# A state layer with eight of sixteen states read out on TensorE, and its products, taps, tanh and gate in another order

**Profiler page.** The page is one execution under the profiler, slowest core; times in us unless marked ns, Lnnn a source line. Parts: engine busy times, 40 slices in busy tenths (PEclk is TensorE's granted clock), DMA queues, the critical chain, the costliest instruction groups (busy, mean ns, idle before and its releaser), DMA issues.

```text
span 391.7 us, 9630 instructions; the slowest of 8 cores (389.4 to 391.7 us)
## 1 busy us (share of the span) xinstructions
PE 354.3 (90%) x3718; PEld 247.2 (63%) x3718; DVE 295.6 (75%) x516; ACT 263.0 (67%) x610; POOL 92.9 (24%) x109
## 2 busy tenths in 40 slices
PE   2677897899999999999969999886999999999997
PEld 0356555566776766689635766454666676776687
DVE  4965879876899876653688999779876998877542
ACT  1145327888889889721586888048788988988711
POOL 3131220000000393000059999000000000591000
PEclk9989989999999999999978999999999999999999
DMA  5700000300000000000053300000300000000000
GB/s 135 182 0 2 0 3 2 55 1 2 3 2 2 3 3 2 0 3 2 2 158 115 109 0 2 0 2 2 55 2 2 3 2 2 2 3 2 0 3 28
DMA packets 18668, 8.73 MB, mean 22 GB/s; under 512 B 11632, under 2 KB 17328, under 8 KB 18624
## 3 DMA queue, kind: packets, MB, share of 16 engines
q1 hardware_dynamic: 16624, 7.40, 7.6%
q10 hardware_dynamic: 2000, 0.72, 0.7%
HBM read 7.30 MB, written 0.82 MB: 21 GB/s over the span
## 4 chain that ended last, share of the span: by engine, by line
PE 71%; DVE 14%; ACT 5%; issue 5%; POOL 3%; DMA 1%; SPq 0%; DVEq 0%; ACTq 0%; POOLq 0%
PE ps L712 15%; PE ps L681 14%; PE ps L699 8%; PE ps L726 6%; PE ps L664 4%; PE ps L837 4%; PE ps L810 4%; POOL arena L489 2%; PE ps L957 2%; PE ps L843 2%; PE ps L950 2%; PE ps L722 2%; DVE arena L1439 1%; ACT arena L1226 1%; PE ps L777 1%
## 5 line engine op out<-in xcount | busy, mean ns | idle before, releaser
L1253 DVE TENSOR_REDUCE nmax<-ps 128x2 f32<-128x1024 f32 x64 | 78.3, 1223 | 29.7 <-PE ps L681 29.2
L1033 ACT ACTIVATE prob<-ps,nmax 128x512 f32<-128x512 f32 x128 | 87.6, 694 | 3.0 <-DVE nmax L1253 2.7
L568 POOL TENSOR_TENSOR arena<-chosen_o,token_of 128x512 f32<-128x512 f32 x32 | 32.9, 1076 | 162.3 <-DVE chosen_o L1340 162.3
L681 PE MATMUL ps<-qk 64*128 64x512 f32 x384 | 61.8, 426 | 2.2 <-ACT prob L1033 1.2
L712 PE MATMUL ps<-probT,v_sb 128*64 128x256 f32 x512 | 62.3, 385 | 0.0
L273 DVE COPY probT<-ps 128x512 f32<-128x512 f32 x64 | 43.6, 681 | 6.9 <-PE ps L699 6.9
L699 PEld LDWEIGHTS ps<-ident,prob 64*128 64x128 f32 x1024 | 41.5, 138 | 11.1 <-issue 3.1
L681 PEld LDWEIGHTS ps<-qk 64*128 64x128 f32 x384 | 31.1, 184 | 27.4 <-issue 12.6
L1200 ACT ACTIVATE probT<-ps 128x512 f32<-128x512 f32 x64 | 38.6, 603 | 13.9 <-PE ps L699 13.8
L712 PEld LDWEIGHTS ps<-probT,v_sb 128*64 128x64 f32 x512 | 34.3, 136 | 15.9 <-issue 0.3
L699 PE MATMUL ps<-ident,prob 64*128 64x64 f32 x1024 | 42.5, 222 | 0.8 <-issue 0.8
(11 more groups left out here) (215 smaller groups left out, 568.5 us busy)
## 6 DMA issues: line engine op xcount, KB each, us to landing
region_c<-rows_d SPq DMA_DIRECT2D x6, 512.0 KB, 6.4
region_c<-in_L_ffn_Wq_dram SPq DMA_DIRECT2D x1, 512.0 KB, 12.5
region_c<-in_L_ffn_Wk_dram SPq DMA_DIRECT2D x1, 512.0 KB, 13.6
gates_d<-gate_o SPq DMA_DIRECT2D x2, 256.0 KB, 3.1
chosen_o<-gates_d SPq DMA_DIRECT2D x2, 256.0 KB, 4.4
region_c<-rows_d SPq DMA_DIRECT2D x2, 256.0 KB, 6.1
x_main<-in_L_attn_x_dram SPq DMA_DIRECT2D x2, 128.0 KB, 3.7
region_c<-in_L_ffn_Wv_dram ACTq DMA_DIRECT2D x1, 256.0 KB, 6.9
```

The costliest lines, as they stand in the source:

```text
L568: pool.tensor_tensor(diag_o[:, b * GB:(b + 1) * GB, o], per_token.rearrange("p g (t e) -> p g t e", t=1).broadcast_to([P, GB, TM, E]), tok ...
L681: ins = pe.matmul(ps[:, SB + 2 * w % 4 + o, :], qk[o * DH:(o + 1) * DH, p % 2, 0, l, j * P:(j + 1) * P], qk[o * DH:(o + 1) * DH, p % 2, 1, ...
L1033: act.activation(prob[:, v % NB, :], ps[:, SB + v % 4, :], ACT.Exp, bias=nmax[:, p, j, o:o + 1], accum_out=den[:, p, j, o:o + 1]).then_inc ...
L1253: dve.tensor_reduce(nmax[:, p, j, :], ps[:, SB + 2 * w % 4:SB + 2 * w % 4 + 2, :], X, ALU.max, negate=True).then_inc(sem("row_max"), 1)
```

**Old kernel.**

- median of 3 runs: 394.08 us (393.14 to 395.12)
- the profiled execution: 393.39 us, its span 391.7 us (slowest core)
- granted TensorE clock, mean of each core: 0.982 to 0.991
- VectorE, scans (L1439): 32 of 1208 ns
- ScalarE, decays (L1042): 32 of 692 ns
- GpSimd, drives (L489): 28 of 1297 ns on region_c, 3 more on the first rows
- scans, first and last start: 200.4 and 246.4 us

**Task.**

```python
xz = layernorm(x) @ W_in
x_branch, z_branch = split(xz)                    # 256 channels each
x_conv = silu(causal_conv4(x_branch) + conv_b)
dt_low, Bm, Cm = split(x_conv @ W_x)              # 64, 16, 16
dt = maximum(sigmoid(dt_low @ W_dt + b_dt) * (DT_MAX - DT_MIN) + DT_MIN, 1e-4)
A = -exp(A_log)                                   # 256 x 16
for t in tokens:                                  # 512
    h = exp(dt_t[:, None] * A) * h + (dt_t * x_t)[:, None] * B_t[None, :]
    y_t = sum(h * C_t, axis=-1)                   # over the 16 states
y = (y + x_conv * D_param) * silu(z_branch)
x = x + y @ W_out
```

**Patch.** The list of turned states goes from seven odd ones to (1, 3, 5, 7, 8, 10, 12, 14), with the diagonals made at steps 2n + 1 and 2n + 2. The products of D and x_conv are issued first in TensorE's part of the scan, before the waits for the bank of C's first row. Tanh and step size of half 0 are done in two halves of the tokens, the first from a bank of its own (`m_step`). The taps of both token halves run in a row on VectorE, with all the silus behind them. The gate takes channel half 0 when its sum is ready, then half 1 in two halves of the tokens. `m_cols` moves to another bank.

```diff
@@ -114,9 +114,9 @@
         UN = NS * HALVES
         ROWS = P - RANK
         NSC, NDC, NBR = 8, 2, 8
-        TURNED = (1, 3, 5, 7, 9, 11, 13)
+        TURNED = (1, 3, 5, 7, 8, 10, 12, 14)
         PLAIN = tuple(n for n in range(NS) if n not in TURNED)
-        DIAG_AT = {4 * k + 3 + part: (k, part) for k in range(len(TURNED)) for part in range(2)}
+        DIAG_AT = {HALVES * n + 1 + part: (k, part) for k, n in enumerate(TURNED) for part in range(2)}
         Z_SILU_AFTER = {12: (0, 0), 15: (0, 1), 18: (1, 0), 21: (1, 1)}
         ROWS_BY_DMA = ((2, 3), (3, 4), (4, 6), (6, 8), (8, 10), (10, 12), (12, 14), (14, 16))
         TOP_PARTS = 6
@@ -163,7 +163,7 @@
             + [(END + (2, 4, 6, 8)[c], "omix", c) for c in range(J)]
             + [(END + (4, 6, 8, 9)[j], "out_rows", j) for j in range(J)],
             "mamba": [(-4, "m_norm", 0), (6, "m_norm", 1)] + [(-3 + c, "m_in", c) for c in range(HALVES)] + [((7, 8, 9, 22)[c], "m_xz", c) for c in range(2 * HALVES)]
-            + [((10, 14)[c], "m_dbl", c) for c in range(2)] + [(21, "m_cols", 0)] + [(17 + 2 * c, "m_dt", c) for c in range(HALVES)] + [(25, "m_out", 0), (27, "m_out", 1)],
+            + [((10, 14)[c], "m_dbl", c) for c in range(2)] + [(21, "m_cols", 0), (16, "m_step", 0)] + [(17 + 2 * c, "m_dt", c) for c in range(HALVES)] + [(25, "m_out", 0), (27, "m_out", 1)],
         }
         IN_STEP = {"vmix": 0, "vturn": 1, "den_turn": 1.5, "att": 2, "mix_turn": 3.2, "pq": 3.4, "pk": 3.5, "att_turn": 4, "omix": 5, "out_rows": 6}
         AT = {(what, c): u for pieces in PIECES.values() for u, what, c in pieces}
@@ -187,7 +187,7 @@
         LEAD_BANK |= {("pq", p): TB for p in range(2)} | {("pk", p): TB + 1 for p in range(2)}
         LEAD_BANK |= {(what, c): (EB, EB + 1, SB + 2, SB + 1)[c] for what in ("value", "value_turn") for c in range(4)}
         LEAD_BANK |= {("vmix", c): EB + c % 2 for c in range(NMIX)}
-        MAMBA_BANK = {("m_norm", 0): 4, ("m_norm", 1): 3, ("m_dbl", 0): 1, ("m_dbl", 1): 2, ("m_cols", 0): 0, ("m_dt", 0): EB, ("m_dt", 1): EB + 1,
+        MAMBA_BANK = {("m_norm", 0): 4, ("m_norm", 1): 3, ("m_dbl", 0): 1, ("m_dbl", 1): 2, ("m_cols", 0): 2, ("m_step", 0): 3, ("m_dt", 0): EB, ("m_dt", 1): EB + 1,
                       ("m_out", 0): EB, ("m_out", 1): EB + 1}
         MAMBA_BANK |= {("m_in", c): EB + c for c in range(HALVES)}
         MAMBA_BANK |= {("m_xz", c): (0, TB + 1, TB, TB + 1)[c] for c in range(2 * HALVES)}
@@ -482,7 +482,7 @@
         def drive(eng, v, done):
 
             n, h = divmod(v, HALVES)
-            eng.wait_ge(sem("dtx"), h + 1)
+            eng.wait_ge(sem("dtx"), h + 2)
             wait_row(eng, n)
             if v >= NSC:
                 eng.wait_ge(sem("summed"), v - NSC + 1)
@@ -629,7 +629,7 @@
                                 if u == M_NORM_AT[h][1]:
                                     layer_norm_power(pool, "m_ln", mb, n, h)
                             if u == SCAN_AT:
-                                pool.wait_ge(sem("dtx"), HALVES)
+                                pool.wait_ge(sem("dtx"), HALVES + 1)
                                 for v in range(UN):
                                     if v not in DVE_DRIVES:
                                         drive(pool, v, sem("drive_pool"))
@@ -855,9 +855,12 @@
                         ins = inner_product(bank, c)
                     elif what == "m_cols":
                         pe.wait_ge(sem("dt_low"), 2)
+                        pe.wait_ge(sem("b_rows"), 1)
                         for j in range(J):
                             ins = pe.transpose(bank[:, j * ROWS:(j + 1) * ROWS], mb["dbl"][RANK:, j * P:(j + 1) * P],
                                                ident[RANK:, RANK:])
+                    elif what == "m_step":
+                        ins = step_product(bank, c, 0)
                     elif what == "m_dt":
                         ins = step_product(bank, c, 1)
                     elif what in ("f_z", "f_norm"):
@@ -909,7 +912,7 @@
                                                 fb["val"][:, j_, :], start=(j_ == 0), stop=(j_ == j))
                     else:
                         assert what == "m_out"
-                        pe.wait_ge(sem("y_gated"), c + 1)
+                        pe.wait_ge(sem("y_gated"), c + 2)
                         for m, j in enumerate(range(J)[half_of(c)]):
                             for h in range(HALVES):
                                 ins = pe.matmul(bank[:, m * D:(m + 1) * D], mb["y"][:, h, j * P:(j + 1) * P],
@@ -933,8 +936,10 @@
 
                     c = turned_steps(v)
                     pe.wait_ge(sem("state"), v + 1)
-                    if c < 2:
-                        pe.wait_ge(sem("b_rows"), c + 1)
+                    if c == 0:
+                        wait_taken(pe, "m_cols", 0, 0)
+                    elif c == 1:
+                        pe.wait_ge(sem("b_rows"), 2)
                     else:
                         pe.wait_ge(sem("stateT"), c - 1)
                     turn_tiles(ps[:, RB + c % 2, :], [mb["scan"][:, v % NSC, j * P:(j + 1) * P] for j in range(J)]).then_inc(
@@ -970,12 +975,11 @@
 
                 def scan_phase():
 
+                    pe.wait_ge(sem("D_diag"), 1)
+                    for h in range(HALVES):
+                        pe.matmul(ps[:, YB + h, :], mb["D_diag"][:, h, :], mb["conv"][:, h, :], start=True, stop=False)
                     wait_taken(pe, "m_xz", 2, 0)
                     c_row(0)
-                    pe.wait_ge(sem("D_diag"), 1)
-                    wait_taken(pe, "m_cols", 0, 0)
-                    for h in range(HALVES):
-                        pe.matmul(ps[:, YB + h, :], mb["D_diag"][:, h, :], mb["conv"][:, h, :], start=True, stop=False)
                     for v in range(UN + 1):
                         if v < UN and v // HALVES in TURNED:
                             turn_state(v)
@@ -1010,14 +1014,14 @@
                         pe.wait_ge(sem("row_pick"), 1)
                         b_row(0)
                     if g == MAMBA_AT + AT["m_dt", 1] + 1:
+                        wait_taken(pe, "m_step", 0, 0)
                         b_row(1)
                     if ("mamba", 0, SCAN_AT) in live(g):
                         scan_phase()
                     if g == MAMBA_AT + AT["m_xz", 0]:
                         first_tokens("m_xz", 2)
                     if g == MAMBA_AT + AT["m_dt", 0]:
-                        for c in range(HALVES):
-                            first_tokens("m_dt", c)
+                        first_tokens("m_dt", 1)
                     for kind, _, u in live(g):
                         warm_up(WARM[kind].get(u, 0))
                     for k, what, c, n in at_step.get(g, ()):
@@ -1036,7 +1040,7 @@
                 def decay_of(v):
 
                     n, h = divmod(v, HALVES)
-                    act.wait_ge(sem("dt"), h + 1)
+                    act.wait_ge(sem("dt"), h + 2)
                     if v >= NDC:
                         act.wait_ge(sem("state"), v - NDC + 1)
                     act.activation(mb["decay"][:, v % NDC, :], mb["th"][:, h, :], ACT.Exp,
@@ -1139,9 +1143,10 @@
                     elif what == "m_xz":
                         act.activation(mb["zs"][:, c - HALVES, :], bank, ACT.Copy)
                         ins = act.activation(mb["y"][:, c - HALVES, :], bank, ACT.Tanh, scale=0.5)
-                    elif what == "m_dt":
+                    elif what in ("m_step", "m_dt"):
                         act.wait_ge(sem("conv_silu"), 2 * HALVES)
-                        ins = act.activation(mb["th"][:, c, :], bank, ACT.Tanh, bias=b_dt_h[:, c:c + 1], scale=0.5)
+                        tokens = slice(0, S) if c == 1 else tokens_of(int(what == "m_dt"))
+                        ins = act.activation(mb["th"][:, c, tokens], bank[:, tokens], ACT.Tanh, bias=b_dt_h[:, c:c + 1], scale=0.5)
                     elif what in ("w_qk", "w_lo"):
                         ins = act.activation((WqT, WkT_)[c // 2][:, 0 if what == "w_qk" else 1, w_pairs(c), :],
                                              bank.rearrange("p (a c) -> p a c", c=P), ACT.Copy, scale=w_scale[c // 2])
@@ -1225,9 +1230,8 @@
                                     act.wait_ge(sem("masks"), 3 + E)
                                     act.activation(out_, in_, ACT.Copy, scale=mine).then_inc(sem("diag_v_act"), 1)
                         if kind == "mamba":
-                            if u == 7:
+                            if u == 8:
                                 conv_tanh(0, 0)
-                            if u == 8:
                                 conv_tanh(1, 0)
                             if u == 9:
                                 conv_tanh(0, 1)
@@ -1421,16 +1425,17 @@
 
                     dve.scalar_tensor_tensor(out=x_, in0=th, scalar=1.0, in1=x_, op0=ALU.add, op1=ALU.mult).then_inc(sem(done), 1)
 
-                def step_size(h):
-                    dt = mb["th"][:, h, :]
```

(39 more changed lines are left out.)

**Forecast.** It took VectorE's chain of 32 scans and 18 reads, in a state layer that runs alone, as the bound. Terms 1.2 + 1.1 + 0.6 + 0.2 + 0.4 - 0.9 = 2.6 us took 394.1 to 391.4 us, range 390.0 to 393.3.

**Effect.** Run time stayed within half a per cent, down by 0.26%.

The kernel took 392.98 us (median of 17 runs, 391.55 to 394.06) against 394.0 us before (17 runs). The ratio is 0.9974 with a 95% interval of 0.9962 to 0.9986, so about 1.0 us less, between 0.55 and 1.5 us. The forecast was 2.6 us less. The ratios leave out runs in which one die ran slower (one of the 17 before, at 415.42 us). The profiled execution took 392.71 us, its slowest core (core 1) a span of 391.0 us.

The account below looks back on a forecast made before the run.

Parts of the forecast that it names:

- the taps in a row: Ahead of the scan: second taps no longer wait 0.4 us for ScalarE, one more silu stands behind them; 0.2 us less.
- the tanh in halves: Ahead of the scan: step sizes begin before the second half is there, GpSimd's drives start earlier; about 0.6 us less.
- the eighth turned state: In the scan: turning eight states leaves 16 reads on VectorE instead of 18; 2 x 0.58 = 1.2 us less.
- moving the products of D: Head of the scan: issued ahead, the 3.75 us of products fill idle time and VectorE's wait goes; about 1.1 us less.
- the gate: Behind the scan: half of the gate runs during its 1.48 us wait for the last sum; 0.4 us less.
- GpSimd nearly level: In the scan: a VectorE that gains 2 us would wait for GpSimd's drive, giving back some 0.3 us.
- a lead of 0.36 us: In the scan: GpSimd's drive begun at 231.81 ended 0.36 us ahead of the scan that uses it.
- The net of 0.3: In the scan: the eighth turned state's 1.2 us, less 0.6 for ScalarE's stall and 0.3 for GpSimd.
- The stall behind states 7 and 8: In the scan: four scans without a read take 4.6 us, ScalarE's work some 6.5; a stall of about 0.6 us.
- The strongest counter-case: In the scan: PE and ScalarE fall behind, late sums hold back drives, 3 to 4 us stall; 395 us; slower: 0.04.

**Why the prediction was wrong.**

**The main cause.** The forecast was 2.6 us less and the kernel took 1.0 us less. On five of the eight cores the state layer went from 73.5 to 72.4 us, 1.1 us. Of this 0.66 came ahead of the scan, from the taps in a row and the tanh in halves (22.4 to 21.7 us from the layer's beginning to the first scan), and 0.48 from the scan (47.0 to 46.5 us), all of it the eighth turned state's. The forecast counted 1.1 us more for moving the products of D, and with them put back alone the scan took the same 46.5 us on every core; and it counted 0.4 us for the gate, whose gain the eighth turned state took back. On the other three cores the layer lost 1.9 to 2.1 us. (The forecast also says 391.4 us where 394.1 less 2.6 gives 391.5.)

**The place of D's products: forecast 1.1 us, nothing on most cores.** This is the step that failed: the forecast took the products, 3.75 us on TensorE at the head of the scan, for the cause of VectorE's idle 1.11 us before a scan, and counted that idle time as won by issuing them sooner. It was read on core 7, the slowest. On core 1 of the same run the same idle time is 0.16 us. Busy time in stretches of 2 or 4 us, with the granted clock behind the five engines (then DMA share and GB/s), core 7 before:

```profile
202.00:204.00 2.00, 1.34 (x2) 0.84 (x3) 2.00 (x3) 2.00 (x6) 2.00 (x2) 0.50 0.95 315
204.00:206.00 2.00, 2.00 (x3) 0.67 (x2) 2.00 (x3) 1.82 (x6) 2.00 (x3) 0.50 1.01 354
206.00:208.00 2.00, 2.00 (x3) 0.34 (x1) 2.00 (x3) 0.85 (x2) 2.00 (x3) 0.50 0.58 221
```

Core 1 before:

```profile
198.00:202.00 4.00, 1.20 (x5) 0.46 (x3) 3.66 (x6) 3.40 (x7) 1.42 (x2) 1.00 0.25 48
202.00:204.00 2.00, 1.23 (x2) 0.71 (x3) 2.00 (x3) 2.00 (x5) 2.00 (x2) 0.73 0.99 281
204.00:206.00 2.00, 2.00 (x3) 0.66 (x2) 2.00 (x3) 1.82 (x6) 2.00 (x3) 0.50 1.02 399
206.00:208.00 2.00, 2.00 (x7) 0.79 (x6) 2.00 (x3) 0.97 (x2) 2.00 (x3) 0.92 0.67 272
```

Core 1 after:

```profile
198.00:202.00 4.00, 3.50 (x16) 1.91 (x15) 3.83 (x8) 4.00 (x8) 0.89 (x1) 1.00 0.19 46
202.00:204.00 2.00, 0.69 (x2) 0.18 (x1) 1.76 (x3) 1.82 (x5) 2.00 (x3) 1.00 0.60 184
```

Core 7 after, a core whose clock fell too:

```profile
204.00:206.00 2.00, 2.00 (x3) 0.50 (x3) 2.00 (x3) 1.83 (x5) 2.00 (x3) 0.54 0.99 363
206.00:208.00 2.00, 2.00 (x7) 1.24 (x7) 2.00 (x3) 1.49 (x4) 2.00 (x2) 0.60 0.93 381
```

Before, TensorE was busy for 1.20 of the 4 us from 198 to 202 on core 1, and the granted clock then fell to 0.50, that is 1.2 of 2.4 GHz; a pass of the products took 1.06 us instead of 0.59. This happened on all eight cores. What differs is when it began and ended: on core 1 the clock was down from 2.4 to 5.8 us after the first scan began, on core 7 from 1.1 to 7.9, and cores 0 and 4 were like core 7. By the Trainium skill, "TensorE: Matmul & The Clock Gate", Part 1: The HAM clock gate, the clock is binary, at half or full rate; the trace agrees, with stretches at 0.50 and 1.00 and values between only where a change falls inside one. The first sums behind the products took 1.91 us on core 7 and, by the timeline of core 1 before, 1.09 us there, with VectorE's idle time below it:

```profile
206.20 1.09 PE L957 MATMUL ps<-arena,ident 128*128 128x512 f32 x2
...
209.55 1.22 DVE L1439 TENSOR_TENSOR_SCAN arena<-ps,arena 128x512 f32<-128x512 f32 x1 [0.16 <-ACT ps L1042]
```

These sums ended 6.8 us after the first scan began on core 1 and 7.8 us on core 7; the idle time differs by 0.95 us as well (1.11 and 0.16), and the scan by 0.8 to 1.0 us (47.0 us on the five cores, 47.8 to 48.0 on the three).

In the kernel after TensorE is busy for 3.50 of those 4 us. The clock stays at 1.00 through D's products on all eight cores; on four of them it falls later, 3.5 to 5.1 us after the first scan began, and their scan is no longer than that of the others (46.5 us).

With the products of D put back alone in the changed kernel, the scan took 46.5 us on all eight cores, though the clock fell on seven. So the place is worth nothing where the drop is short and GpSimd covers it. The long drop cost 0.8 to 1.0 us of scan, on three cores of the profiled run before and on none after. It also stood on one core of the kernel before with GpSimd's silu products moved behind its last drive, where the scan took 47.9 us and 46.6 to 46.8 on the other seven. That the new place of the products is what removed it is not shown, since with them put back no core had it either; the taps and the tanh changed TensorE's work ahead of them as well (on core 0 it was busy for 1.75 of the 4 us ahead of them with the products put back, and for 0.49 before). The slowest core sets the time, so part of the 1.0 us may be this; how often the long drop comes was not measured.

**What covered it was GpSimd.** The forecast took VectorE's scans and reads for the chain, called GpSimd nearly level, and gave it 0.3 us. The chain of waits of core 1 before, from 201 to 240 us, opens with the shares by engine and line:

```profile
by line: POOL arena L489 46.3%; issue 36.0%; POOL arena L582 6.0%; PE ps L950 5.8%; DVE arena L1439 2.9%; PE ps L957 2.2%; POOL arena L579 2.2%; ACT region_b L1050 1.5%; DVE arena L1447 0.4%; POOLq L488 0.1%; ACT ps L1042 0.1%; DVEq L514 0.
```

Over half of it runs through GpSimd's drives (L489; one product of dt x and B for each step of the scan) and its four silu products (L579, L582); "issue" is time in which the engine waited for nothing that the profile shows. The drives follow each other every 1.24 us, 31 of them, and the four products take 5.2 us more: 43.6 us, of a scan of 47.0. Where this holds VectorE is seen at the 23rd scan. Core 1 before (its first scan began at 200.48):

```profile
231.24 12.44 POOL L489 TENSOR_TENSOR arena<-m_dtx,region_c 128x512 f32<-128x512 f32 x10
...
232.69 1.22 DVE L1439 TENSOR_TENSOR_SCAN arena<-ps,arena 128x512 f32<-128x512 f32 x1
```

That scan began 32.2 us after the first one here, and after the change at 233.27, which is 32.3 us after the first (201.01): nothing that VectorE or TensorE saved between the two arrived on this core. The forecast read a lead of 0.36 us from the end of the drive to the start of this scan. But where the scan had to wait, it began 233.27 - 231.86 = 1.41 us after its drive did, and on core 7 before, 1.60 us (231.81 to 233.41). So the slack there was 0.2 us, and on core 1, at 1.45 us, there was next to none. With the four silu products behind the last drive, the scan fell by 0.2 to 0.3 us in the kernel before, by 0.6 in the kernel after, and by 0.8 in the kernel after with seven states.

**The eighth turned state: forecast 1.2 us, less 0.6 for ScalarE and 0.3 for GpSimd.** The net of 0.3 was near: 0.5 us in the scan, and 0.2 once the tail is counted. Two reads of 0.58 us go; with seven states instead of eight in the changed kernel the scan takes 47.0 instead of 46.5 us. The stall behind states 7 and 8 was foreseen and is 0.7 us once GpSimd is out of the way (0.26 and 0.45 us of VectorE's idle time). Making the diagonals of these two states two steps sooner then brought 0.6 us, 45.9 to 45.3.

**The gate by halves: forecast 0.4 us, 0.3 gained and lost again.** The mechanism works: with seven states the last stretch, from the start of the last read to the addition of the output product, is 3.9 instead of 4.2 us. But with state 14 turned, its transposes, copies and products stand on TensorE until 248.2, and the last sums cannot start when VectorE's reads are done, so that the stretch is 4.2 us again. The forecast treated the two parts as independent.

**Taps and tanh: forecast 0.2 and 0.6 us, measured 0.3 and 0.4.** From the last addition before the layer, the silus end after 8.0 instead of 8.3 us and the step product starts after 13.0 instead of 13.7. Together 0.7 us, the largest real gain, and all of it arrives, since VectorE and GpSimd both start with it. The forecast expected the second taps to stop waiting for ScalarE; they wait 0.94 us instead of 0.40, but begin sooner all the same, 5.1 instead of 5.5 us after that addition. The two parts are told apart by these rows alone, as no run puts either back; the stretch to the first scan stays 21.7 us with seven turned states and with D's products put back, which leaves the taps and the tanh, with the banks that moved for them, as its cause.

**The strongest counter-case**, that late sums hold back the drives and 3 to 4 us are lost, did not come: no wait of VectorE in the changed kernel's scan is longer than 0.6 us.

**What to carry to other kernels.**

Read an idle time on several cores before it becomes a term of a sum: here one number was 1.11 us on the profiled core and 0.16 on another, whose clock had come back 2 us sooner. Where two engines run level, a saving on one is worth no more than the slack of the other; read that slack against a place where the one had to wait for the other, and test it by moving the other's side work away. When the engine that takes over work is needed right behind the last item, keep the last items off it.

**What the runs showed of the hardware.**

The granted clock of TensorE fell on all eight cores of the kernel before at the same piece of work, and the cores, which run the same program, differed in how long it stayed down: from 2.4 to 5.8 us after the first scan began on core 1, from 1.1 to 7.9 on core 7.

A scan that waited for its drive began 1.41 us after the drive did, though the drives follow each other every 1.24 us.

A product of two 128x512 tiles took 1.30 us by its record on GpSimd (mean of 28 in the kernel before) and 0.69 us on VectorE, a factor of 1.9. By the Trainium skill, "GPSIMD Engine Reference", 3.1 Elementwise — side-by-side cycle accounting, an addition with 2048 elements is 1.96 times slower on GpSimd; the trace roughly agrees for a product with 512.
